# Expert weights in a single buffer that is rewritten at each expert's last tile, with the expert stage's operands on multiples of 64 bytes

## The edit

The expert stage keeps one copy of the split weights (`W` columns in place of `2 * W`) and six raw buffers, one for each piece, in place of three. Column 2 of the table now says that a tile is its expert's last one with another expert behind it. At that tile, ScalarE and VectorE overwrite the gate pieces after gate is multiplied, the up pieces after up, and the down pieces one step later, after down. TensorE waits for gate, up and down apart, and addresses weights by constants. The raw pieces of expert e+1 are loaded as soon as those of e are split. `quarter`, a tile of 4 bytes per partition, is allocated behind `x`, `turned`, `xT`, `hT` and `y` and no longer ahead of them. In the third stage the load of the first `raw` buffer is issued by ScalarE's queue, and the second stands behind the first piece of W_o in SyncE's queue.

```diff
@@ tile_numbers
-    link(dve.tensor_scalar(valid[:], expert[:], E - 1.5, None, ALU.is_lt))
-    link(dve.tensor_tensor(tiles_f[:, :, 2], first[:], valid[:], ALU.mult))
+    link(dve.tensor_scalar(first[:], tile, 1.0, None, ALU.add))
+    link(dve.tensor_tensor(past[:], first[:].unsqueeze(2).broadcast_to(shape), of_expert, ALU.is_ge))
+    link(dve.tensor_reduce(expert[:], past[:], AX_X, ALU.add))
+    link(dve.scalar_tensor_tensor(out=tiles_f[:, :, 2], in0=expert[:], scalar=float(E - 1), in1=tiles_f[:, :, 1],
+                                  op0=ALU.min, op1=ALU.subtract))
@@ project_and_route, sync
-            load(0, 0)
-            load(0, 1)
             for k in range(H // PIECE):
+                if k == 1:
+                    load(0, 1)
                 sp.dma_start(wo[1][:, k * PIECE:(k + 1) * PIECE, :].bitcast(F32),
@@ project_and_route, scalar
+            for g in range(GROUPS):
+                act.dma_start(raw[0][:, g * GH:(g + 1) * GH, :], oT_h[0][g][:, :, 0:P]).then_inc(raw_in[0], 16)
             split(0, 0)
@@ run_experts
-    PIECES, RING = 6, 3
+    PIECES, IN, OUT = 6, 4, 2
-        raw = [mem.sb(f"raw{i}", [P, PIECE]) for i in range(RING)]
-        w = [mem.sb(f"w_{s}", [P, 2 * W], F32R) for s in HI_LO]
+        raw = [mem.sb(f"raw{q}", [P, PIECE]) for q in range(PIECES)]
+        w = [mem.sb(f"w_{s}", [P, W], F32R) for s in HI_LO]
-        quarter = mem.sb("quarter", [P, 1])
         xg = [mem.sb(f"x{i}", [P, QUARTERS, D // QUARTERS]) for i in range(2)]
         turned = mem.sb("turned", [P, DC, P])
         xT = [mem.sb(f"xT_{s}", [P, DC, P], F32R) for s in HI_LO]
         silu, inner = mem.sb("silu", [P, M]), mem.sb("inner", [P, M])
         hT = [mem.sb(f"hT_{s}", [P, MC, P], F32R) for s in HI_LO]
         y = [mem.sb(f"y{i}", [P, D]) for i in range(2)]
+        quarter = mem.sb("quarter", [P, 1])
@@ run_experts, scalar
                     for q in pieces:
-                        act.wait_ge(raw_in[q % RING], (e - 1) * (PIECES // RING * 16) + q // RING * 16 + 16)
-                        act.activation(w[0][:, ds(base + q * PIECE, PIECE)], raw[q % RING][:], ACT.Copy).then_inc(w_hi, 1)
+                        act.wait_ge(raw_in[q], e * 16 + 16)
+                        if q >= IN:
+                            act.wait_ge(y_ok, t * 2 + q - IN + 1)
+                        act.activation(w[0][:, q * PIECE:(q + 1) * PIECE], raw[q][:], ACT.Copy).then_inc(
+                            w_hi if q < IN else down_hi, 1)
...
                 act.activation(silu[:], g_ps[:, 0:M], ACT.Silu).then_inc(silu_ok, 1)
-                split(due, after, base, (0, 1))
+                split(*now, t, (0, 1))
...
                     turn(t + 1)
-                split(due, after, base, (2, 3))
+                    split(*now, t, (2, 3))
                 if not first(k, i):
                     result(*earlier(k, i), t - 1)
+                    split(*following(act, *earlier(k, i)), t - 1, (4, 5))
...
-                split(due, after, base, (4, 5))
@@ run_experts, tensor
                     if not first(k, i):
+                        pe.wait_ge(w_lo, e * IN + m * 2 + 2)
                         pe.wait_ge(read, t)
...
-                                           [a[:, ds(base + start + c * M, M)] for a in w], c == 0, c == DC - 1)
+                                           [a[:, start + c * M:start + (c + 1) * M] for a in w], c == 0, c == DC - 1)
...
                 for n, read in enumerate((y0_out, y1_out)):
+                    pe.wait_ge(down_lo, e * OUT + n + 1)
...
-                                           [a[:, ds(base + DOWN + n * PIECE + c * BANK, BANK)] for a in w],
+                                           [a[:, DOWN + n * PIECE + c * BANK:DOWN + n * PIECE + (c + 1) * BANK] for a in w],
...
-                if not first(k, i):
-                    pe.wait_ge(w_lo, e * PIECES + PIECES)
-                multiply_in(k, i, base)
+                multiply_in(k, i)
```

More of the change, by code:

```diff
@@ L928, in tile_numbers @@
     link(dve.tensor_scalar(valid[:], expert[:], E - 0.5, None, ALU.is_lt))
-    link(dve.tensor_scalar(first[:], place[:], 0.0, None, ALU.is_equal))
     link(dve.tensor_tensor(place[:], place[:], valid[:], ALU.mult))
@@ L1334, in run_experts @@
         tiles_in = mem.sem("tiles_in")
-        first_in = [mem.sem(f"first{q}_in") for q in range(PIECES)]
-        raw_in = [mem.sem(f"raw{i}_in") for i in range(RING)]
+        raw_in = [mem.sem(f"raw{q}_in") for q in range(PIECES)]
         w_hi, w_lo = mem.sem("w_hi"), mem.sem("w_lo")
+        down_hi, down_lo = mem.sem("down_hi"), mem.sem("down_lo")
         slot_in = [mem.sem(f"slot{i}_in") for i in range(2)]
@@ L1386, in number, with following @@
             return eng.value_load(tiles[0:1, ds(at(k, i) * TILE_COLS + col, 1)], min_val=0, max_val=top)
+        def following(eng, k, i):
+            return number(eng, k, i, 2, 1), eng.snap(number(eng, k, i, 1, E - 1) + 1)
         @block.sync
@@ L1402, in load, with wait_split @@
                 src = piece(e, q)
-                sp.dma_start(raw[q % RING][:].rearrange("p (c n) -> p c n", n=src.shape[2]), src).then_inc(raw_in[q % RING], 16)
+                sp.dma_start(raw[q][:].rearrange("p (c n) -> p c n", n=src.shape[2]), src).then_inc(raw_in[q], 16)
+            def wait_split(e, q):
+                if q < IN:
+                    sp.wait_ge(w_lo, e * IN + q + 1)
+                else:
+                    sp.wait_ge(down_lo, e * OUT + q - IN + 1)
             for q in range(PIECES):
@@ L1407, in _ @@
                     sp.wait_ge(x_in[0], QUARTERS * 16)
[L1408 to L1413, removed]
+                load(0, q)
+            with sp.Fori(0, E - 1) as e:
                 after = sp.snap(e + 1)
                 for q in range(PIECES):
-                    sp.wait_ge(w_lo, e * PIECES + q + 1)
+                    wait_split(e, q)
                     sp.sem_inc(carry, 1)
[L1418 to L1421, removed]
+                    load(after, q)
         @block.gpsimd
@@ L1470, in _, with split @@
             act.wait_ge(tiles_in, 48)
-            def split(due, e, base, pieces):
+            def split(due, e, t, pieces):
                 with act.If(due > 0):
                     for q in pieces:
-                        act.wait_ge(raw_in[q % RING], (e - 1) * (PIECES // RING * 16) + q // RING * 16 + 16)
-                        act.activation(w[0][:, ds(base + q * PIECE, PIECE)], raw[q % RING][:], ACT.Copy).then_inc(w_hi, 1)
+                        act.wait_ge(raw_in[q], e * 16 + 16)
[3 more added lines that the diff above has]
+                            w_hi if q < IN else down_hi, 1)
                 with act.Else():
@@ L1509, in _ @@
                     turn(0)
-                act.wait_ge(first_in[q], 16)
+                act.wait_ge(raw_in[q], 16)
                 part = slice(q * PIECE, (q + 1) * PIECE)
-                act.activation(w[0][:, part], w[1][:, part].bitcast(F32), ACT.Copy).then_inc(w_hi, 1)
+                act.activation(w[0][:, part], raw[q][:], ACT.Copy).then_inc(w_hi if q < IN else down_hi, 1)
             def step(k, i, final):
                 t = at(k, i)
-                due = number(act, k, i, 2, 1)
-                after = act.snap(number(act, k, i, 1, E - 1) + 1)
-                base = act.snap(after % 2 * W)
+                now = following(act, k, i)
                 act.wait_ge(g_ok, t + 1)
                 act.activation(silu[:], g_ps[:, 0:M], ACT.Silu).then_inc(silu_ok, 1)
-                split(due, after, base, (0, 1))
+                split(*now, t, (0, 1))
                 if there(i, AHEAD, final):
@@ L1541, in _, with multiply_in @@
             pe.nop()
-            def multiply_in(k, i, base):
+            def multiply_in(k, i):
                 t = at(k, i)
+                e = number(pe, k, i, 1, E - 1)
                 pe.wait_ge(x_lo, t * 2 + 2)
@@ L1563, in turn_inner, with multiply_out @@
                 mm.then_inc(h_ok, 1)
-            def multiply_out(k, i, base):
+            def multiply_out(k, i):
                 t = at(k, i)
+                e = number(pe, k, i, 1, E - 1)
                 pe.wait_ge(h_lo, t + 1)
                 for n, read in enumerate((y0_out, y1_out)):
+                    pe.wait_ge(down_lo, e * OUT + n + 1)
                     if not first(k, i):
@@ L1577, in step @@
             def step(k, i, final):
-                e = number(pe, k, i, 1, E - 1)
-                base = pe.snap(e % 2 * W)
+                multiply_in(k, i)
                 if not first(k, i):
-                    pe.wait_ge(w_lo, e * PIECES + PIECES)
-                multiply_in(k, i, base)
-                if not first(k, i):
-                    before = number(pe, *earlier(k, i), 1, E - 1)
-                    multiply_out(*earlier(k, i), pe.snap(before % 2 * W))
+                    multiply_out(*earlier(k, i))
                 turn_inner(k, i)
             last = trips(pe, step)
-            before = number(pe, last, UNROLL - 1, 1, E - 1)
```

(30 more changed lines are left out.)

## The computation

```python
def xattn(q, kv, seg_id):                       # q (2, 2048, 1024), kv (2 x 512 keys)
    kv_c, q_c = kv @ W_kvc, q @ W_dq
    scores = (q_nope @ k_nope.T + rope(q_rope) @ rope(k_rope).T) * scale
    scores = where((k_ids <= seg_id) & (k_ids >= seg_id - 8), scores, -1e30)
    return (softmax(scores) @ v).reshape(...) @ W_o

def ffn(h):                                     # T = 4096 rows of D = 1024, E = 32, M = 384
    weights, chosen = top_k(softmax(h @ gate_kernel), 8)
    weights /= weights.sum()
    for e in range(32):                         # rows sorted by expert
        y[rows of e] = (silu(h_e @ gate_proj[e]) * (h_e @ up_proj[e])) @ down_proj[e]
    return sum over the 8 chosen of weights * y

x = x + xattn(layernorm(x), ctx, itok)
x = x + ffn(layernorm(x))
```

## The kernel as it stood

| what | before |
|---|---|
| median of three runs | 6801.16 us |
| profiled execution, its own time | 6805.49 us |
| its span in the profile | 6803.9 us |
| TensorE matmul busy | 6586.8 us (97%), 33628 instructions |
| TensorE weight load busy | 5814.5 us (85%) |
| VectorE busy | 3518.5 us (52%) |
| ScalarE busy | 2592.4 us (38%) |
| GpSimd busy | 2097.2 us (31%) |
| granted TensorE clock, mean | 0.99 |
| start of the third stage's products, of the experts' products | 2352.2 us, 3195.3 us |

### One profiled run, no edit

One profiled execution on the slowest core, in us unless ns is written; L12 is line 12 of the kernel. 1 busy time (PEld: TensorE's weight loads), 2 busy tenths in 40 slices (PEclk: granted clock), 3 DMA queues, 4 the chain that ended last, 5 costly groups with the idle time before them and its releaser, 6 DMA issues.

```text
span 6803.9 us, 124338 instructions
## 1 busy us (share of the span) xinstructions
PE 6586.8 (97%) x33628; PEld 5814.5 (85%) x33629; DVE 3518.5 (52%) x6638; ACT 2592.4 (38%) x4522; POOL 2097.2 (31%) x1999
## 2 busy tenths in 40 slices
PE   7989999999999899996999999999999999999998
PEld 6768888888888688885999999999999999999998
DVE  5657777777777634444444443444444444444442
ACT  3456666666666522222223222323223223332321
POOL 0010000100100023333445444544544545454453
PEclk9999999999999999997999999999999999999999
DMA  6542222122221333333445554545545545554543
GB/s 210 185 153 95 82 95 82 59 96 82 82 80 64 115 109 105 108 108 120 109 108 136 112 133 106 134 110 118 122 109 148 122 108 136 136 136 108 122 106 70
DMA packets 526344, 768.87 MB, mean 113 GB/s; under 512 B 217024, under 2 KB 352321, under 8 KB 526146
## 3 DMA queue, kind: packets, MB, share of 16 engines
q1 hardware_dynamic: 255330, 474.93, 20.6%
q0 software_dynamic: 110016, 292.17, 20.2%
q10 hardware_dynamic: 160928, 0.91, 1.3%
HBM read 527.10 MB, written 250.09 MB: 114 GB/s over the span
## 4 chain that ended last, share of the span: by engine, by line
PE 44%; DMA 2%; DVE 2%; issue 2%; ACTq 1%; ACT 1%; DVEq 1%; SPq 0%; POOL 0%; POOLq 0%
PE d_gate L60 5%; PE d_gate L62 5%; PE d_gate L61 5%; PE d_up L60 5%; PE d_up L62 5%; PE d_up L61 5%; PE d_yps L60 5%; PE d_yps L62 5%; PE d_yps L61 5%; DMA d_raw<-in_L_ffn_down_proj 2%; PE d_hturn L1562 1%; ACT d_w_hi L1477 1%; DVE d_w_lo L67 1%; ACTq L1386 1%; DVE d_xT_lo L67 1%
## 5 line engine op out<-in xcount | busy, mean ns | idle before, releaser
L1437 POOL DMA_INDIRECT d_x<-x1n,d_rows x1088 | 1120.9, 1030 | 357.2 <-issue 317.8
L1447 POOL DMA_INDIRECT out_rows<-d_y,d_slots x272 | 473.4, 1741 | 1488.0 <-issue 1401.3
L60 PE MATMUL d_gate<-d_w_hi,d_xT_hi 128*128 x2176 | 763.2, 351 | 68.8 <-DVE d_xT_lo L67 66.9
L61 PE MATMUL d_gate<-d_w_lo,d_xT_hi 128*128 x2176 | 739.7, 340 | 0.0
L62 PE MATMUL d_gate<-d_w_hi,d_xT_lo 128*128 x2176 | 739.4, 340 | 0.0
L62 PE MATMUL d_up<-d_w_hi,d_xT_lo 128*128 x2176 | 736.8, 339 | 0.0
L61 PE MATMUL d_up<-d_w_lo,d_xT_hi 128*128 x2176 | 736.8, 339 | 0.0
L60 PE MATMUL d_up<-d_w_hi,d_xT_hi 128*128 x2176 | 736.8, 339 | 0.0
L1493 ACT ACTIVATE d_xT_hi<-d_turned 128x512 fp32r<-128x512 f32 x544 | 313.8, 625 | 938.3 <-PE d_up L62 510.6
L60 PE MATMUL d_yps<-d_w_hi,d_hT_hi 128*128 x1632 | 648.3, 397 | 1.3 <-DVE d_hT_lo L67 1.3
L62 PE MATMUL d_yps<-d_w_hi,d_hT_lo 128*128 x1632 | 642.1, 393 | 0.0
(11 more groups left out here) (239 smaller groups left out, 14961.0 us busy)
## 6 DMA issues: line engine op xcount, KB each, us to landing
d_raw<-in_L_ffn_gate_proj SPq DMA_DIRECT2D x62, 768.0 KB, 5.1
d_raw<-in_L_ffn_up_proj SPq DMA_DIRECT2D x62, 768.0 KB, 5.0
d_raw<-in_L_ffn_down_proj SPq DMA_DIRECT2D x62, 768.0 KB, 6.5
outT<-b_out SPq DMA_DIRECT2D x129, 256.0 KB, 2.1
c_raw<-outT SPq DMA_DIRECT2D x128, 256.0 KB, 5.0
b_qc_hi<-qcT_hi SPq DMA_DIRECT2D x32, 768.0 KB, 4.3
b_qc_lo<-qcT_lo SPq DMA_DIRECT2D x32, 768.0 KB, 5.8
d_tokens<-table ACTq DMA_DIRECT2D x1088, 0.5 KB
```

The costliest lines, as they stand in the source:

```text
L60: pe.matmul(out, lhsT_hi, rhs_hi, start=start, stop=False)
L61: pe.matmul(out, lhsT_hi, rhs_lo, start=False, stop=False)
L1437: pool.indirect_dma_start(xg[i % 2][:, n, :], None, x1n.rearrange("t (a d) -> (t a) d", a=QUARTERS), bass.IndirectOffsetOnAxis(rows[i][:, ...
L1447: pool.indirect_dma_start(out, bass.IndirectOffsetOnAxis(slots[i][:, 0:1].bitcast(U32), 0), y[i % 2][:], None, compute_op=ALU.add).then_in ...
```

## Forecast, written ahead of the run

TensorE, busy 97% of the span, was taken to bound the kernel where the change acts. The sum was 6801 - 95 - 20 - 5 = 6681 us, predicted as 6680 us, range 6635 to 6785.

## On the chip

Change in run time: -0.77%.

The changed kernel takes 6750.34 us, median of four runs (6749.49 to 6751.81), against 6800.26 us for the kernel before, also the median of four (6797.24 to 6813.88): ratio 0.9923, 95% interval 0.9906 to 0.9940. That is 50 us faster. The forecast was 6680 us, 120 us faster.

What follows compares the result with a forecast made beforehand.

Steps and rivals of the forecast that it cites:

- The step that failed: Expert stage: 512-column matmuls start 0.0064 us closer, 0.115 us per tile in down; gate and up perhaps 0.31 more; about 95 us.
- The term for waits: Expert stage: six raw buffers loaded an expert ahead take away about 20 of 25.3 us that TensorE waits for split activations.
- The term for the two queues: Before the third stage: W_o no longer behind the raw loads shortens TensorE's 21.0 us wait by about 5 us.
- Rewriting in place: Expert stage: adds a chain at each of 31 expert changes, but up has over half a step to arrive; nothing added.
- The strongest rival: Up pieces about 2 us late at 31 changes, cadence unchanged: 62 us less 25 saved, near 6838 us; slower: chance 0.07.

## Looking back

### Why the prediction was right in its direction and wrong in its size

The kernel became 50 us faster (6800.26 to 6750.34 us); 120 us had been forecast, the sum of 95 us for a shorter distance between matmuls, 20 us for waits at changes of expert, and 5 us for the third stage's loads. The direction held. Each of the three sizes was off, the largest most.

**The main cause of the gain is the raw buffers.** Before, the expert's six raw weight pieces came through a ring of three, and ScalarE, inside the split of the next expert's weights into a high part and a remainder, stood still until the fourth piece landed. Everything that the running tiles still needed from ScalarE stood behind it, and TensorE lost 40.2 us, 38.4 of them in 34 of the 271 steps from one tile's transposes to the next's. With one raw buffer more in the kernel before and nothing else changed but where and when the pieces are loaded, that loss fell to 0.0 us and the kernel took 6765.27 us against 6801.70, ratio 0.9945 (0.9928 to 0.9961). Splitting the last two pieces a step later with the ring of three took away the waits for these two (52.5 to 0.5 us) and kept that for the fourth; it left 48.9 us of loss and took 6813.46 us. Nearly all of the rest of the gain is the place of the activation tiles, 13.3 us.

**The step that failed: without the register address and the small tile ahead of the stationary operand, matmuls start up to 0.0064 us closer together, worth 95 us.** It measured 13.3 us. The distance between starts fell by 0.0008 us, from 0.1767 to 0.1759 us for 384 columns in the up product and from 0.2331 to 0.2323 us for 512, so that the step from tile to tile fell from 13.000 to 12.951 us. Two runs part the two conditions: with the 4-byte tile alone moved behind the activations, the step is 12.951 us while weights are still addressed by a register, and with that tile alone put back in the changed kernel it is 13.000 us. So the place is worth 271 x 0.049 = 13.3 us, and the constant address nothing. The forecast had taken the third stage's 0.2266 us for what the expert stage would reach once two visible differences were gone. That the stages differ was read rightly; that these two differences make the gap was a guess from a comparison with several more differences in it. One more was tried: with 72 down matmuls in a row in place of 18 they still start 0.232 us apart. The rest of the gap, 0.0056 us a matmul of 512 columns, stays unexplained.

**The term for waits was right in its mechanism and half its size.** 20 us were forecast from 25.3 us of listed waits for the split activations; 40.2 us were gained. The list of waits counts the idle time between a matmul's modelled end and the next start. At one change it shows 0.21 us of waiting where the step lasted 13.46 us in place of 13.00. Summed over all steps but the stage's first and the one where the loop over tiles is left, TensorE's idle time before the change is 27.9 us, waits for other operands included, and the loss by starts 40.2 us. Starts, not idle times, give the loss. The Trainium skill, page "Perfetto Trace Analysis", section "Summary: the profiler window per engine type", has TensorE's window run to an estimated end; the trace here is in keeping with it, as idle time counted from that end comes to 27.9 us of the 40.2.

**The term for the two queues had the wrong sign.** 5 us of gain were forecast. From attention's last matmul to the projection's first it took 22.64 us with the two queues and 20.78 us with the loads back on one in the same kernel; over all traces it is 22.3 to 22.6 us with two (three traces) and 20.8 to 22.0 us with one (five), so the cost is about 1 us. With two queues W_o's first piece landed 9.6 us after attention's last matmul and no longer 17.0 us. That didn't help, because the activations, which the first product needs as well and which ScalarE splits first, now came 6.7 us later. The Trainium skill, page "Trainium Kernel Development and Optimization", section "Key Constraints", says that queues of several engines share the same 16 DMA engines and only save issue time. The traces agree: to issue the eight activation loads took 5.62 us on one queue, and 2.89 and 3.18 us on two side by side, while the last of the eight landed 13.8 us after attention's last matmul with one and 16.5 us after it with two, and the DMA engines were busy for 0.90 and 0.88 of the 20 us from 2333 to 2353.

**Rewriting in place cost nothing, as forecast.** In the changed kernel 269 of 271 steps last 12.95 or 12.96 us, changes of expert included. The strongest rival, that up pieces come 2 us late at each change and make the kernel slower, did not occur.

Smaller parts: the first tile's path from its first product to its transposes fell from 18.7 to 15.4 us. The projection started 2.8 us later, 1.2 us of it in the gap just named; the other 1.6 us lie in attention, whose code is the same. Its last eleven matmuls start 0.43 us apart in that execution and not 0.23, after a wait of 1.41 us that the kernel before has too; the granted clock there is 0.50 (the level of 1.2 GHz) against 1.00. It isn't the change: in the kernel before with four raw buffers attention's last matmul starts at 2332.30 us too, against 2332.33 in the changed kernel and 2330.74 in the kernel before.

### What to carry to other kernels

When an engine that works in program order also prepares the next block's data, count the buffers by what it must never wait for: here one raw buffer more, for the piece that stood ahead of the running tile's work, was worth 36 us, while 47 us of waits behind that work cost TensorE nothing. Measure such losses by the distance between a fixed instruction of successive tiles, since TensorE's listed idle time showed only 27.9 of 40.2 us. Before a difference in the pace of matmuls between two stages enters a sum at full size, ask which of their many differences makes it; a kernel with one line moved would have priced the small tile's place at 13 us.

### What the runs showed that was not expected

A 4-byte tile ahead of the activations in SBUF costs TensorE 0.049 us in a tile of 69 matmuls, about 0.4%: 13.000 against 12.951 us in four kernels, with weights at a register's address or a constant one. Only these two places were tried. That the tiles behind it start on multiples of 64 bytes once it is gone, as the title has it, is not shown: no trace holds an address, and laid out without gaps from the stage's first tile, the sizes in the code would put them 32 bytes past such a multiple.

The distances within a tile form a pattern that changes with the place. With the small tile ahead, those of the down matmuls repeat about 0.237, 0.231 and 0.233 us; with it behind, in the kernel with 72 of them in a row, one in seven takes 0.241 us and the others 0.228 to 0.233 us. In the third stage, behind a first one of 0.315 us, the mean distances begin between 0.225 and 0.232 us after other work and settle at 0.2267 us by the 15th matmul; in the expert stage they didn't settle in 72. No run here tells why.
